# The last stage of a mixture-of-experts block: where the shared output and the two routed rows are added

## The chip, the cores and the metric

One core of a Trainium2 chip runs the whole program. The metric is the device time of one execution in microseconds. Engines are named as in the profile: PE is TensorE (matmuls), PEld its weight loads, DVE is VectorE, ACT is ScalarE, POOL is GpSimd and SP is SyncE, which issues most of the DMAs.

## What is computed

The input x has 8 batches of 1024 tokens with 128 features. The first half, `x1 = x + layernorm(attention(layernorm(x)))`, is not touched by the change. The second half is a mixture of experts over `xf = layernorm(x1)`, with its result normalised again and added:

```
out = swiglu(xf, sWg, sWu, sWd)                       # the shared expert
for e in range(8):                                    # w is zero but for each token's top two experts
    out = out + w[:, e:e+1] * swiglu(xf, Wg[e], Wu[e], Wd[e])
x = x1 + (out - mean(out)) / sqrt(var(out) + 1e-5)
```

All inputs and outputs are f32.

## The kernel before, in words

The kernel has three stages. The first walks over the 8 batches with attention, the router and the shared expert. Token (p, t) of a batch lies in partition p, tile t, with 8 tiles of 128 features. For each batch the buffer `keep` holds x1 in its first 1024 columns and, from column 1024 on, the output of the shared expert (written by L825); 8 more columns hold a mean. The chosen rows are scattered to DRAM (`slots_dram`), sorted by expert.

The second stage runs 136 units of 128 rows each: load, transpose (L685), gate and up projection (L713), a product on VectorE (L1015), transposes (L691), the down projection (L698), scaling by the row's weight on ScalarE (L848), and a scatter by GpSimd to `routed_dram` (L469). There each token has two rows of 128 features next to each other, one per chosen expert, already weighted.

The third stage adds and normalises. It begins when SyncE has seen every scatter land (L387). Its parts, per batch b unless something else is said:

- `load_pair` (L375 to L378): SyncE loads the 1 MB of the batch's routed rows into a slot, a tile [128, 8 tiles, 2 rows, 128]. There are four slots, made of the memory of the expert weights `wgu_hi` and `wgu_lo`, which are not needed any more. Six loads are queued first; the others stand in SyncE's queue behind the stores of earlier batches (L389 to L394).
- `add_pair` (L479): GpSimd adds the two routed rows of every token, in place, in SBUF.
- `c_stats` (L1411): VectorE adds that sum to the shared output in `keep` (L1417), then takes the statistics of each tile (L927), aggregates them (L932) and adds epsilon (L935).
- `c_scale` (L1422): the reciprocal root by three Newton steps on VectorE (L910, L914, L917, L920), then the shift (L1428, L1432).
- the norm: ScalarE for the first `act_tiles` tiles of a batch (L885), VectorE for the others (`c_norm`, L1443), in place in `keep`.
- the last add, of x1: GpSimd for batches 0 to 5 (`add_x1`, L483), VectorE for batches 6 and 7 (`c_add`, L1451).
- `store` (L380 to L385): SyncE writes the batch out.

Batches go through the statistics in groups, `C_GROUPS` = (first batch, batches, tiles for ScalarE): three groups of two batches with all 8 tiles on ScalarE, then two groups of one batch with 5 tiles on ScalarE and 3 on VectorE. VectorE's order is written out in the loop at L1455: statistics of group g, scale of group g, with the adds of group g-1 (where VectorE does them) put in behind the shift, then its share of the norm. TensorE has nothing to do in this stage.

TensorE writes to PSUM: eight banks of 512 f32 columns, in four pairs, `bank_p`, `bank_t`, `bank_g` and `bank_h`. The second stage uses `bank_t`, `bank_g` and `bank_h`. One batch of 8 tiles takes two banks.

Of the kernel before, what the change touches and what calls it, by code (L numbers as in the profile page):

```python
# [19 lines left out]
E = 128  # L20
# [10 lines left out]
SLOTS = NE * CAP + NE * P  # L31
PADS = 2 * (NE * P + NE * P)
SLOTS_C = 4
PAIRS_FIRST = 4
C_ADD_AT = (11, 12)
POOL_ADDS = 6

C_GROUPS = ((0, 2, 8), (2, 2, 8), (4, 2, 8), (6, 1, 5), (7, 1, 5))
QU = 8
GROUPS = UNITS // QU  # L40
HALF = QU // 2
# [27 lines left out]
def program(nc, x, w_qkv, b_qkv, w_proj, b_proj, ln_scale, ln_bias, gate_w, wg, wu, wd, swg, swu, swd, out):  # L69
# [12 lines left out]
    with ctx:  # L82
# [6 lines left out]
        def sem(name):  # L89
            return ctx.enter_context(nc.semaphore(name))  # L90
# [133 lines left out]

        ring = [bank_g[0], bank_h[0], bank_g[1], bank_h[1]]


        w_loaded, sw_loaded, ew_loaded = sem("w_loaded"), sem("sw_loaded"), sem("ew_loaded")
        x_loaded = [sem("x_loaded0"), sem("x_loaded1")]
# [13 lines left out]
        ssilu, sy_sb = sem("ssilu"), sem("sy_sb")  # L243
        silu, ht_sb, y_sb = sem("silu"), sem("ht_sb"), sem("y_sb")
        y_normed = sem("y_normed")
        pool_added = sem("pool_added")

        norm_done = sem("norm_done")
        u_dve, u_act, xn_act = sem("u_dve"), sem("u_act"), sem("xn_act")
# [16 lines left out]
        y_out = [sem("y_out0"), sem("y_out1")]  # L266
        stored = sem("stored")
        pair_in = [sem(f"pair_in{i}") for i in range(SLOTS_C)]
        pair_sum, pair_read = sem("pair_sum"), sem("pair_read")

        def of(b, n, k=0):

# [38 lines left out]
        @block.sync  # L311
        def _(sp):
            def load_x(b):
                if b >= 2:
                    sp.wait_ge(x_loaded[b % 2], 16 * (b // 2))
                sp.dma_start(kept(b, 0, NT * E), x_v[b, :, :]).then_inc(x_loaded[b % 2], 16)

            load_x(0)
            sp.dma_start(wqkv[:, :], w_qkv).then_inc(w_loaded, 16)
            for i in range(3):  # L320
                sp.dma_start(bias3[i:i + 1, :], b_qkv.rearrange("(a n) -> a n", a=1)).then_inc(w_loaded, 16)
            sp.dma_start(gate_t[:, :], gate_w.rearrange("e f -> f e"), allow_slow_non_contiguous=True).then_inc(w_loaded, 16)
            sp.dma_start(ln_sc[:, :], ln_scale.rearrange("(f a) -> f a", a=1)).then_inc(w_loaded, 16)
            sp.dma_start(ln_bi[:, :], ln_bias.rearrange("(f a) -> f a", a=1)).then_inc(w_loaded, 16)
            load_x(1)
            sp.dma_start(swgu[:, 0:INTER], swg).then_inc(sw_loaded, 16)
            sp.dma_start(swgu[:, INTER:2 * INTER], swu).then_inc(sw_loaded, 16)
            sp.dma_start(swdn[:, :].rearrange("p (c n) -> p c n", c=IC), swd.rearrange("(c p) n -> p c n", p=P)).then_inc(sw_loaded, 16)

            for h in range(2):  # L330
                e = slice(h * NE // 2, (h + 1) * NE // 2)
                stage = gu_stage[:, h, :].rearrange("p (e n) -> p e n", e=NE // 2)
                sp.dma_start(stage[:, :, 0:INTER], wg[e, :, :].rearrange("e p n -> p e n")).then_inc(ew_loaded, 16)
                sp.dma_start(stage[:, :, INTER:2 * INTER], wu[e, :, :].rearrange("e p n -> p e n")).then_inc(ew_loaded, 16)
            for e in range(NE):
                sp.dma_start(wdn[:, e, :].rearrange("p (c n) -> p c n", c=IC), wd[e, :, :].rearrange("(c p) n -> p c n", p=P)).then_inc(ew_loaded, 16)

            sp.wait_ge(consts, 1)
            sp.dma_start(slots_dram[NE * CAP:SLOTS, :].rearrange("(p e) n -> p (e n)", p=P),
                         spare_rows[:, :, :].rearrange("p e n -> p (e n)")).then_inc(spare_in, 16)  # L340

            for b in range(2, B):
                if b == B - 2:
                    sp.wait_ge(w_split, 4)
                load_x(b)


            sp.wait_ge(pads_ready, 1)
            for e in range(NE):
                row = sp.value_load(pad_i[0:1, e:e + 1], min_val=0, max_val=NE * CAP - P)  # L350
                sp.dma_start(slots_dram[ds(row, P), :], pad_rows[:, e, :]).then_inc(pads_in, 16)


            sp.wait_ge(table_ready, 1)
            sp.wait_ge(pads_in, 16 * NE)
            sp.wait_ge(spare_in, 16)
            for i in range(2):
                sp.wait_ge(choice_out[i], 16 * NT * B)

            def load_unit(n, i):  # L360
                row = sp.value_load(unit_row[0:1, ds(n, 1)], min_val=0, max_val=SLOTS - P)
                sp.dma_start(xb[:, i, :], slots_dram[ds(row, P), :]).then_inc(xb_in[i // HALF], 16)

            for i in range(QU):
                load_unit(i, i)
            with sp.Fori(1, GROUPS) as j:
                for i in range(QU):
                    if i % HALF == 0:
                        sp.wait_ge(yi_sb, of(j, 2, i // HALF - 1))
                        sp.sem_inc(sp_passed, 1)  # L370
                    sp.wait_ge(xbT_ps, of(j, QU, i - QU + 1))
                    load_unit(j * QU + i, i)


            def load_pair(b):  # L375
                if b >= SLOTS_C:
                    sp.wait_ge(pair_read, b - SLOTS_C + 1)
                sp.dma_start(pair(b).rearrange("p t c n -> p (t c n)"), routed_v[b, :, :]).then_inc(pair_in[b % SLOTS_C], 16)  # L378

            def store(b):  # L380
                if b < POOL_ADDS:
                    sp.wait_ge(pool_added, b + 1)
                else:
                    sp.wait_ge(res_ready, b - POOL_ADDS + 1)
                sp.dma_start(out_v[b, :, :], kept(b, 0, NT * E)).then_inc(stored, 16)  # L385

            for i in range(2):  # L387
                sp.wait_ge(y_out[i], 16 * HALF * GROUPS)
            for b in range(SLOTS_C + 2):  # L389
                load_pair(b)  # L390
            for b in range(B):
                store(b)
                if b + SLOTS_C + 2 < B:
                    load_pair(b + SLOTS_C + 2)  # L394
            sp.wait_ge(stored, 16 * B)
# [3 lines left out]
        def _(pool):  # L399
# [71 lines left out]
            with pool.Fori(0, GROUPS) as j:  # L471
                for i in range(QU):
                    scatter_y(j * QU + i, i, j * 2 + (i // HALF + 1))


            def add_pair(b):
                pool.wait_ge(pair_in[b % SLOTS_C], 16 * (b // SLOTS_C + 1))
                pool.sem_inc(pool_passed, 1)
                g.tensor_tensor(pair(b)[:, :, 0, :], pair(b)[:, :, 0, :], pair(b)[:, :, 1, :], ALU.add).then_inc(pair_sum, 1)  # L479

            def add_x1(b):
                pool.wait_ge(y_normed, b + 1)
                g.tensor_tensor(kept(b, 0, NT * E), kept(b, 0, NT * E), kept(b, NT * E, 2 * NT * E), ALU.add).then_inc(pool_added, 1)  # L483

            for b in range(PAIRS_FIRST):
                add_pair(b)
            for b in range(POOL_ADDS):
                if b + PAIRS_FIRST < B:
                    add_pair(b + PAIRS_FIRST)
                add_x1(b)  # L490


        @block.tensor
        def _(pe):
# [236 lines left out]
            hid_t(UNITS - 1, (UNITS - 1) % 2)  # L731
            down(UNITS - 1, (UNITS - 1) % 2, e[QU - 1])


        @block.scalar
        def _(act):
# [141 lines left out]

            for g, (first, batches, act_tiles) in enumerate(C_GROUPS):
                act.wait_ge(rc_ready, g + 1)  # L880
                for h in range(batches):
                    for t in range(act_tiles):
                        y = kept(first + h, (NT + t) * E, (NT + t + 1) * E)
                        at = slice(h * NT + t, h * NT + t + 1)
                        ins = A(y, y, ACT.Identity, bias=shift[:, g % 2, at], scale=r_c[:, g % 2, at])  # L885
                    ins.then_inc(y_normed, 1)


# [1 line left out]
        def _(dv):  # L890
# [520 lines left out]
            def c_stats(g):  # L1411

                first, batches, _ = C_GROUPS[g]
                for b in range(first, first + batches):
                    dv.wait_ge(pair_sum, b + 1)
                    shared = kept(b, NT * E, 2 * NT * E).rearrange("p (t n) -> p t n", n=E)
                    v.tensor_tensor(shared, shared, pair(b)[:, :, 0, :], ALU.add).then_inc(pair_read, 1)  # L1417
                dv.wait_ge(pair_read, first + batches)
                dv.sem_inc(dve_passed, 1)
                yield from stats(lambda t: kept(first + t // NT, (NT + t % NT) * E, (NT + t % NT + 1) * E), st_c, mv_c, ve[:, 0:batches * NT], batches * NT)  # L1420

            def c_scale(g):  # L1422

# [11 lines left out]
            def c_norm(g):  # L1435
# [3 lines left out]
                for h in range(batches):  # L1439
                    for t in range(act_tiles, NT):  # L1440
                        y = kept(first + h, (NT + t) * E, (NT + t + 1) * E)
                        at = slice(h * NT + t, h * NT + t + 1)
                        inc(v.tensor_scalar(y, y, r_c[:, g % 2, at], shift[:, g % 2, at], ALU.mult, ALU.add))  # L1443

            def c_add(g, k):

# [8 lines left out]
            for g in range(len(C_GROUPS)):  # L1455
                for _ in c_stats(g):
                    pass
                if g >= 2:
                    dv.wait_ge(y_normed, C_GROUPS[g - 1][0])
                add = c_add(g - 1, normed) if g and C_GROUPS[g - 1][0] >= POOL_ADDS else iter(())  # L1460
                for i, _ in enumerate(c_scale(g)):
                    if i in C_ADD_AT:
                        next(add, None)
# [29 lines left out]
```

## Time and profile before

| | us |
|---|---|
| median of three runs | 693.29 |
| lowest, highest of them | 692.63, 696.10 |
| the profiled execution, its own time | 694.27 |
| span of the profiled execution, first to last instruction | 692.5 |
| busy in the span: PE, DVE, ACT, POOL | 457.8, 397.7, 325.8, 307.5 |
| mean granted TensorE clock (1.00 is 2.4 GHz, 0.50 is 1.2 GHz) | 0.868 |

All times in the views are microseconds from the start of the span, mean durations are in ns. A row of the order of time stands for one or more neighbouring instructions of an engine: start, time that they take together, engine, line, operation, output and inputs, and their number. Brackets at its end give the idle time of the engine before it and what ended that. The lines of a view that groups instructions have number, total busy time and mean of one.

### The profile page before, as it was taken

How to read it: one execution, taken by the hardware profiler on the slowest of the kernel's cores; microseconds unless marked ns; L12 is line 12 of the kernel's file. 1: busy time of each engine (PE TensorE's matmuls, PEld its weight loads, DVE VectorE, ACT ScalarE, POOL GpSimd, SP SyncE). 2: the span in 40 equal slices, each digit the busy share in tenths (PEclk: the TensorE clock that was granted, in tenths of full speed). 3: DMA queues.
4: the chain of work that ended last, by engine and by line, in shares of the span. 5: the costliest groups of instructions: out<-in, count | busy, mean ns of one | idle time of the engine just before them, and what ended most of it. 6: DMA issues, size and time to landing. Idle time of an engine off the chain costs nothing.

```text
span 692.5 us, 11763 instructions
## 1 busy us (share of the span) xinstructions
PE 457.8 (66%) x2573; PEld 337.3 (49%) x2574; DVE 397.7 (57%) x1756; ACT 325.8 (47%) x882; POOL 307.5 (44%) x325
## 2 busy tenths in 40 slices
PE   0648898687868686516606998998989988950000
PEld 0336565455546565314304776776767766740000
DVE  4787888486858585915402444444444444426997
ACT  2234556254545453112203666666666665740462
POOL 3700034344444444344571555555555544547551
PEclk9888999799989998756956999999999999985555
DMA  8500000011111110111212222222222222228513
GB/s 267 194 33 0 1 27 30 31 35 35 35 33 33 34 36 30 36 34 35 68 60 56 77 85 76 77 76 77 81 76 81 79 77 76 68 75 325 180 63 121
DMA packets 39142, 50.47 MB, mean 73 GB/s; under 512 B 8515, under 2 KB 31686, under 8 KB 38086
## 3 DMA queue, kind: packets, MB, share of 16 engines
q1 hardware_dynamic: 30662, 31.74, 14.8%
q0 software_dynamic: 8448, 18.37, 7.4%
q8 instruction: 12, 0.20, 0.1%
q14 instruction: 20, 0.16, 0.1%
HBM read 26.36 MB, written 23.72 MB: 72 GB/s over the span
## 4 chain that ended last, share of the span: by engine, by line
PE 34%; DMA 21%; issue 14%; DVE 14%; POOL 12%; ACT 4%; SPq 0%; another core or an unknown queue 0%; POOLq 0%; ACTq 0%; DVEq 0%
DMA slots_dram<-u_row,slot_i 19%; PE bank_h L698 12%; PE bank_g L713 11%; POOL slots_dram L459 10%; PE bank_h L691 5%; DVE st_c L927 2%; PE bank_t L685 2%; DVE keep L1417 2%; POOL routed_dram L469 1%; ACT hidT L760 1%; PE bank_p L551 1%; POOL wgu_hi L479 1%; DVE r_c L910 1%; DVE st_r L942 1%; DVE r_c L920 1%
## 5 line engine op out<-in xcount | busy, mean ns | idle before, releaser
L459 POOL DMA_INDIRECT slots_dram<-u_row,slot_i x128 | 123.7, 966 | 206.7 <-DMA slots_dram<-u_row,slot_i 118.6
L469 POOL DMA_INDIRECT routed_dram<-att,yi x136 | 130.6, 960 | 125.5 <-issue 62.7
L698 PE MATMUL bank_h<-wdn,hidT 128*128 x544 | 93.1, 294 | 19.6 <-ACT hidT L760 18.1
L1364 DVE TENSOR_TENSOR xbT_lo<-bank_t,xbT_hi 128x128 fp32r<-128x128 f32 x136 | 39.7, 292 | 112.0 <-ACT xbT_hi L840 87.3
L698 PEld LDWEIGHTS bank_h<-wdn,hidT 128*128 128x128 f32 x544 | 71.5, 191 | 58.8 <-issue 58.6
L1015 DVE TENSOR_TENSOR hid<-act_g,bank_g 128x256 f32<-128x256 f32 x136 | 57.3, 421 | 36.7 <-ACT act_g L756 23.8
L848 ACT ACTIVATE att<-bank_h,yw 128x128 f32<-128x128 f32 x136 | 50.0, 368 | 44.4 <-PE bank_h L698 29.7
L713 PE MATMUL bank_g<-wgu_hi,xbT_lo 128*128 x136 | 66.2, 487 | 2.2 <-issue 1.2
L756 ACT ACTIVATE act_g<-bank_g 128x256 f32<-128x256 f32 x136 | 52.5, 386 | 32.1 <-PE bank_g L713 26.6
L685 PE MATMUL bank_t<-ident,u_row 128*128 128x128 f32 x136 | 37.5, 277 | 27.8 <-DMA u_row<-slots_dram 27.8
L713 PE MATMUL bank_g<-wgu_lo,xbT_hi 128*128 x136 | 54.7, 402 | 0.0
L713 PE MATMUL bank_g<-wgu_hi,xbT_hi 128*128 x136 | 54.1, 398 | 0.0
L760 ACT ACTIVATE hidT<-bank_h 128x256 f32<-128x256 f32 x136 | 51.4, 378 | 4.9 <-PE bank_h L691 4.5
L691 PE MATMUL bank_h<-ident,hid 128*128 128x128 f32 x272 | 52.3, 274 | 0.0
L840 ACT ACTIVATE xbT_hi<-bank_t 128x128 fp32r<-128x128 f32 x136 | 37.8, 279 | 30.5 <-PE bank_t L685 29.3
L885 ACT ACTIVATE keep<-keep,shift,r_c 128x128 f32<-128x128 f32 x58 | 22.9, 479 | 48.7 <-DVE shift L1432 48.7
L598 PE MATMUL bank_t<-ident,u_row 128*128 128x128 f32 x64 | 13.2, 347 | 45.6 <-DVE u_row L1101 45.6
L551 PE MATMUL bank_p<-wqkv,xnT 128*128 128x256 f32 x128 | 38.3, 401 | 0.0
L691 PEld LDWEIGHTS bank_h<-ident,hid 128*128 128x128 f32 x272 | 34.6, 143 | 0.3 <-issue 0.2
L568 PE MATMUL bank_g<-uT,swgu 128*128 128x512 f32 x56 | 33.2, 678 | 0.0
L685 PEld LDWEIGHTS bank_t<-ident,u_row 128*128 128x128 f32 x136 | 19.3, 143 | 28.1 <-DMA u_row<-slots_dram 28.0
L550 PE MATMUL bank_p<-bias_bf,ones_bf 128*128 128x256 bf16 x64 | 18.4, 288 | 21.9 <-DVE pqT L997 14.1
(217 smaller groups left out, 984.8 us busy)
## 6 DMA issues: line engine op xcount, KB each, us to landing
u_row<-slots_dram SPq DMA_DIRECT2D x136, 72.0 KB
keep<-in_L_attn_x SPq DMA_DIRECT2D x8, 512.0 KB, 4.0
wgu_hi<-routed_dram SPq DMA_DIRECT2D x4, 1024.0 KB, 5.6
wgu_lo<-routed_dram SPq DMA_DIRECT2D x4, 1024.0 KB, 8.2
out_dram<-keep SPq DMA_DIRECT2D x8, 512.0 KB, 2.6
routed_dram<-att,yi POOLq DMA_INDIRECT x136
slots_dram<-u_row,slot_i POOLq DMA_INDIRECT x128
keep<-in_L_ffn_Wg SPq DMA_DIRECT2D x2, 512.0 KB, 6.2
```

The costliest lines, as they stand in the source:

```text
L459: g.indirect_dma_start(slots_dram, bass.IndirectOffsetOnAxis(ap=slot_i[par][:, c * NT + t:c * NT + t + 1], axis=0), u_row[par][:, t, :], N ...
L469: g.indirect_dma_start(routed_dram, bass.IndirectOffsetOnAxis(ap=yi[:, i:i + 1], axis=0), yb[:, i, :], None).then_inc(y_out[i // HALF], 16)
L551: last = mm(o, xnT[:, t * P:(t + 1) * P], wqkv[:, E:3 * E], start=False, stop=True)
L685: nc.tensor.transpose(bank_t[i % 2][:, 0:E], xb[:, i % QU, 0:E], ident[:, :]).then_inc(xbT_ps, 1)
L691: last = nc.tensor.transpose(bank_h[i][:, c * P:(c + 1) * P], hid[:, i, c * P:(c + 1) * P], ident[:, :])
L698: last = mm(bank_h[i][:, INTER:INTER + E], hidT[:, i, c * P:(c + 1) * P], wdn[:, ds(e, 1), c * E:(c + 1) * E].rearrange("p e n -> p (e n)" ...
L713: last = mm(bank_g[i % 2][:, :], xbT[a][:, i % 2, :], wgu[b_][:, ds(e[i], 1), :].rearrange("p e n -> p (e n)"), start=a == 1, stop=b_ == 1)
L756: A(act_g[:, i, :], bank_g[i][:, 0:INTER], ACT.Silu).then_inc(silu, 1)
L760: A(hidT[:, i, :], bank_h[i][:, 0:INTER], ACT.Copy).then_inc(ht_sb, 1)
L848: A(yb[:, i, :], bank_h[i % 2][:, INTER:INTER + E], ACT.Copy, scale=yw[:, i:i + 1]).then_inc(y_sb, 1)
L1015: v.tensor_tensor(hid[:, i, :], act_g[:, i, :], bank_g[i][:, INTER:2 * INTER], ALU.mult).then_inc(hid_sb, 1)
L1364: v.tensor_tensor(xbT[1][:, i, :], bank_t[i][:, 0:E], xbT[0][:, i, :].bitcast(f32), ALU.subtract).then_inc(xbT_lo, 1)
```

## The change

GpSimd adds nothing any more in the last stage. TensorE does the sums: for each batch it multiplies the identity with the shared output (two matmuls of 512 columns, `start=True`) and then with the first and the second routed row of every token (four matmuls, `start=False`), all into the same two PSUM banks. The batch's six f32 matmuls leave the sum of the three in PSUM. Statistics (L927) and both norms (L885, L1443) read PSUM instead of `keep`; the norms still write to `keep`. VectorE's add at L1417 is gone, and VectorE does the last add of x1 for all eight batches. In the two single-batch groups ScalarE takes 4 tiles and VectorE 4, so that the two read different banks.

Four batches have banks at a time. The shared outputs of batches 0 to 3 are put in ahead; that of batch b from 4 on waits until batch b-4 is normalised by ScalarE. The semaphore `c_sum` counts finished banks; it releases the statistics and the slots of the loads.

```diff
-PAIRS_FIRST = 4
 C_ADD_AT = (11, 12)
-POOL_ADDS = 6
-
-C_GROUPS = ((0, 2, 8), (2, 2, 8), (4, 2, 8), (6, 1, 5), (7, 1, 5))
+
+C_GROUPS = ((0, 2, 8), (2, 2, 8), (4, 2, 8), (6, 1, 4), (7, 1, 4))
...
+        def c_bank(b):
+            return (bank_p, bank_t, bank_g, bank_h)[b % SLOTS_C]
+        def summed(b, t):
+            return c_bank(b)[t // 4][:, t % 4 * E:(t % 4 + 1) * E]
...
             def load_pair(b):
                 if b >= SLOTS_C:
-                    sp.wait_ge(pair_read, b - SLOTS_C + 1)
+                    sp.wait_ge(c_sum, 2 * (b - SLOTS_C + 1))
...
             def store(b):
-                if b < POOL_ADDS:
-                    sp.wait_ge(pool_added, b + 1)
-                else:
-                    sp.wait_ge(res_ready, b - POOL_ADDS + 1)
+                sp.wait_ge(res_ready, b + 1)
...
-            def add_pair(b):
-                pool.wait_ge(pair_in[b % SLOTS_C], 16 * (b // SLOTS_C + 1))
-                pool.sem_inc(pool_passed, 1)
-                g.tensor_tensor(pair(b)[:, :, 0, :], pair(b)[:, :, 0, :], pair(b)[:, :, 1, :], ALU.add).then_inc(pair_sum, 1)
-
-            def add_x1(b):
-                pool.wait_ge(y_normed, b + 1)
-                g.tensor_tensor(kept(b, 0, NT * E), kept(b, 0, NT * E), kept(b, NT * E, 2 * NT * E), ALU.add).then_inc(pool_added, 1)
-
-            for b in range(PAIRS_FIRST):
-                add_pair(b)
-            for b in range(POOL_ADDS):
-                if b + PAIRS_FIRST < B:
-                    add_pair(b + PAIRS_FIRST)
-                add_x1(b)
...
+            def sum_shared(b):
+
+                if b == SLOTS_C - 1:
+                    pe.wait_ge(y_sb, UNITS)
+                if b >= SLOTS_C:
+                    pe.wait_ge(y_normed, b - SLOTS_C + 1)
+                for h in range(2):
+                    mm(c_bank(b)[h][:, :], ident[:, :], kept(b, (NT + 4 * h) * E, (NT + 4 * h + 4) * E), start=True, stop=False)
+
+            def sum_pair(b):
+
+                pe.wait_ge(pair_in[b % SLOTS_C], 16 * (b // SLOTS_C + 1))
+                for h in range(2):
+                    for c in range(2):
+                        last = mm(c_bank(b)[h][:, :], ident[:, :], pair(b)[:, 4 * h:4 * h + 4, c, :], start=False, stop=c == 1)
+                    last.then_inc(c_sum, 1)
+
+            for b in range(SLOTS_C):
+                sum_shared(b)
+            sum_pair(0)
+            for b in range(1, B):
+                sum_pair(b)
+                if b + SLOTS_C - 1 < B:
+                    sum_shared(b + SLOTS_C - 1)
...
-                        ins = A(y, y, ACT.Identity, bias=shift[:, g % 2, at], scale=r_c[:, g % 2, at])
+                        ins = A(y, summed(first + h, t), ACT.Identity, bias=shift[:, g % 2, at], scale=r_c[:, g % 2, at])
...
                 for b in range(first, first + batches):
-                    dv.wait_ge(pair_sum, b + 1)
-                    shared = kept(b, NT * E, 2 * NT * E).rearrange("p (t n) -> p t n", n=E)
-                    v.tensor_tensor(shared, shared, pair(b)[:, :, 0, :], ALU.add).then_inc(pair_read, 1)
-                dv.wait_ge(pair_read, first + batches)
-                dv.sem_inc(dve_passed, 1)
-                yield from stats(lambda t: kept(first + t // NT, (NT + t % NT) * E, (NT + t % NT + 1) * E), st_c, mv_c, ve[:, 0:batches * NT], batches * NT)
+                    dv.wait_ge(c_sum, 2 * (b + 1))
+                yield from stats(lambda t: summed(first + t // NT, t % NT), st_c, mv_c, ve[:, 0:batches * NT], batches * NT)
...
-                        inc(v.tensor_scalar(y, y, r_c[:, g % 2, at], shift[:, g % 2, at], ALU.mult, ALU.add))
+                        inc(v.tensor_scalar(y, summed(first + h, t), r_c[:, g % 2, at], shift[:, g % 2, at], ALU.mult, ALU.add))
...
-                add = c_add(g - 1, normed) if g and C_GROUPS[g - 1][0] >= POOL_ADDS else iter(())
+                add = c_add(g - 1, normed) if g else iter(())
```

## Rows read from the trace of the kernel before

**Rows 1.** The chain that ended last, in order of time: start, us, what.

```profile
620.06 4.67 DMA wgu_hi<-routed_dram
```

**Rows 2.** Instructions in order of time, all engines, the last stage.

```profile
624.90 5.80 POOL L479 TENSOR_TENSOR wgu_hi<-wgu_hi 128x1024 f32<-128x1024 f32 x2 [6.52 <-DMA wgu_hi<-routed_dram]
...
634.23 3.19 DVE L927 BATCH_NORM_STATS2 st_c<-keep 128x6 f32<-128x128 f32 x16 [0.15 <-DVE keep L1417]
...
641.28 0.18 DVE L1432 TENSOR_TENSOR shift<-keep,shift 128x16 f32<-128x16 f32 x1
...
641.49 6.26 ACT L885 ACTIVATE keep<-keep,shift,r_c 128x128 f32<-128x128 f32 x16 [24.88 <-DVE shift L1432]
...
649.36 2.34 POOL L483 TENSOR_TENSOR keep<-keep 128x1024 f32<-128x1024 f32 x1
649.47 2.26 DVE L910 TENSOR_SCALAR r_c<-ve 128x16 int32<-128x16 int32 x1
...
658.70 3.19 DVE L927 BATCH_NORM_STATS2 st_c<-keep 128x6 f32<-128x128 f32 x16 [0.15 <-DVE keep L1417]
...
670.14 1.65 DVE L927 BATCH_NORM_STATS2 st_c<-keep 128x6 f32<-128x128 f32 x8 [0.16 <-DVE keep L1417]
...
678.90 0.86 DVE L1443 TENSOR_SCALAR keep<-keep,r_c,shift 128x128 f32<-128x128 f32 x3
...
681.04 1.65 DVE L927 BATCH_NORM_STATS2 st_c<-keep 128x6 f32<-128x128 f32 x8 [0.15 <-DVE keep L1417]
...
685.93 0.17 DVE L1432 TENSOR_TENSOR shift<-keep,shift 128x8 f32<-128x8 f32 x1
...
688.27 1.23 DVE L1451 TENSOR_TENSOR keep<-keep 128x1024 f32<-128x1024 f32 x1 [0.26 <-ACT keep L885]
```

**Rows 3.** TensorE in order of time: its last matmuls in the run.

```profile
615.50 0.71 PE L698 MATMUL bank_h<-wdn,hidT 128*128 x4 [0.60 <-issue]
```

**Rows 4.** TensorE in order of time: f32 matmuls of 512 columns.

```profile
319.89 1.92 PE L568 MATMUL bank_g<-uT,swgu 128*128 128x512 f32 x2
321.60 2.37 PE L589 MATMUL bank_g<-swdn,hid_s 128*128 128x128 f32 x16
...
329.35 1.02 PE L568 MATMUL bank_g<-xnT,swgu 128*128 128x512 f32 x2
330.21 1.02 PE L568 MATMUL bank_h<-xnT,swgu 128*128 128x512 f32 x2
```

**Rows 5.** Stretches: length, busy (x) of PE PEld DVE ACT POOL, clock, DMA share, GB/s.

```profile
317.00:318.00 1.00, 0.28 (x8) 0.28 (x9) 0.93 (x7) 1.00 (x1) 0.69 (x2) 0.50 0.21 74
...
322.00:323.00 1.00, 1.00 (x9) 1.00 (x8) 0.59 (x1) 0.00 (x0) 0.66 (x1) 0.77 0.17 46
...
326.00:327.00 1.00, 0.00 (x0) 0.00 (x0) 0.90 (x7) 0.00 (x0) 0.94 (x1) 1.00 0.20 74
...
371.00:372.00 1.00, 0.84 (x2) 0.75 (x3) 0.26 (x2) 0.00 (x0) 0.00 (x0) 0.50 0.34 72
...
377.00:378.00 1.00, 1.00 (x7) 0.77 (x6) 0.12 (x2) 0.83 (x3) 0.00 (x0) 0.96 0.27 74
...
617.00:620.00 3.00, 0.00 (x0) 0.00 (x0) 0.00 (x0) 0.00 (x0) 0.96 (x1) 0.90 0.11 44
```

**Rows 6.** VectorE in order of time: two instructions that read PSUM.

```profile
64.43 0.49 DVE L1041 TENSOR_TENSOR att<-bank_p,zr 128x128 f32<-128x128 f32 x2
```

**Rows 7.** Groups by line, whole run: number, busy us, mean ns, idle before.

```profile
L927 DVE BATCH_NORM_STATS2 st_c<-keep 128x6 f32<-128x128 f32 x64 | 12.9, 278 | 0.8 <-DVE keep L1417 0.8
...
L848 ACT ACTIVATE att<-bank_h,yw 128x128 f32<-128x128 f32 x136 | 50.0, 368 | 44.4 <-PE bank_h L698 29.7
...
L691 PE MATMUL bank_h<-ident,hid 128*128 128x128 f32 x272 | 52.3, 274 | 0.0
L840 ACT ACTIVATE xbT_hi<-bank_t 128x128 fp32r<-128x128 f32 x136 | 37.8, 279 | 30.5 <-PE bank_t L685 29.3
L885 ACT ACTIVATE keep<-keep,shift,r_c 128x128 f32<-128x128 f32 x58 | 22.9, 479 | 48.7 <-DVE shift L1432 48.7
```

More of the change, by code:

```diff
@@ L245, in program @@
         y_normed = sem("y_normed")
-        pool_added = sem("pool_added")
         norm_done = sem("norm_done")
@@ L268, in program @@
         pair_in = [sem(f"pair_in{i}") for i in range(SLOTS_C)]
-        pair_sum, pair_read = sem("pair_sum"), sem("pair_read")
+        c_sum = sem("c_sum")
         def of(b, n, k=0):
```

## The prediction

> **What bounds the kernel now.** I read the times first: the profiled execution took 694.27 us, its span is 692.5 us, the median of three runs is 693.29 us. What I add up on the span therefore gets 0.8 us added to stand against the median. The change touches only what comes after the routed units, so I read that stage alone. The chain of waits shows how it opens: the loads of the routed rows are issued at 620.06 and pair 0 is there 4.7 us later [rows 1]. Then the instructions in order of time: GpSimd adds pairs 0 and 1 without a gap from 624.90, so pair 1 was there by 627.3; VectorE's own adds follow, and from 634.23 on VectorE is one strand, 16 tiles of statistics, reciprocal root and shift until 641.46, then the next group at once; the third and fourth groups' statistics start at 658.70 and 670.14 [rows 2]. ScalarE and GpSimd run beside it. GpSimd still costs VectorE time: the small L910 instruction at 649.47 takes 2.26 us, and it ends with the GpSimd add begun at 649.36 [rows 2]. So the stage is bound by VectorE, with its stalls against GpSimd, and TensorE is idle in it after the last projection, from 616.2 [rows 3].
>
> **What the change does to the order.** Call S(b) the two matmuls that put batch b's shared output into two banks, P(b) the four that add its routed rows. Eight banks hold four batches. TensorE's order is S0 S1 S2 S3 P0 P1 S4 P2 S5 P3 S6 P4 S7 P5 P6 P7. S(4) waits until batch 0 has been normalised out of its banks, and P(2), though its own bank is ready, stands behind it; the statistics of group 1 need P(3). So statistics, scale, ScalarE's norm and the sums of the next group, four steps that overlap today, follow one another twice.
>
> **One matmul.** The operands are f32, and an f32 matmul with 512 columns is two instructions: the projections L568 begin one every 0.86 us at the full clock (329.35, 330.21) and every 1.71 us at half (319.89, 321.60) [rows 4]. The 48 matmuls are thus 41 us at 2.4 GHz and 82 us at 1.2 GHz. I take these for strided routed rows too; no row shows that stride.
>
> **The start.** S0 to S3 are 8 x 0.86 = 6.9 us from 616.2, done at 623.1, before pair 0 lands at 624.9; the landing hides them, and without this cover they would stand in the path with 6.9 us. P0 and P1 follow: 624.9 + 8 x 0.86 + 0.2 to finish = 632.0. Group 0's statistics start there, 2.2 us earlier than now. This asks that the clock holds over the 1.8 us between. The granted clock stayed at 1.00 (2.4 GHz) over 326 to 327 with TensorE idle, but its mean is 0.90 over 617 to 620, so it fell some 3.5 us after the last matmul [rows 5]. I take holding; had it fallen, half speed would cost some 2.7 us, and all of it at half 6.9 us.
>
> **One group after the other.** From one start of statistics to the next:
> VectorE: 634.23 to 641.46, 7.2 us [rows 2]. The tiles now lie in PSUM. Two instructions of L1041 with a PSUM operand and as many elements take 0.49 us together [rows 6]; statistics from SBUF take 0.28 each and 3.19 for 16, so two take 0.47 [rows 2, 7]. I take no extra. If each started only when the one before had ended, 16 would cost 1.3 us more. The Trainium skill's page VectorE: DVE Perf Modes, section on the TRN2 errata, prices a VectorE instruction at 120 cycles plus its elements from PSUM against 58 from SBUF; by that 64 tiles of statistics cost an estimated 4.1 us more and the total would be 712.8 us; the rows named do not show it.
> ScalarE, eight tiles of the first batch: 6.26 us for 16 is 0.39 us each from SBUF [rows 2]. A PSUM source with a pointer scale takes 0.37 (L848), a bare one 0.28 (L840), against 0.48 for L885 by itself [rows 7]; less the 0.09 by which neighbours overlap, a tile costs 0.28 (0.19 to 0.39). I take 0.28, from L848, the nearest in operands: 2.3 us.
> TensorE: S4 P2 S5 P3, 12 matmuls in one piece, since the second batch's norm ends while P2 runs. The engine has been idle for 9.6 us, so it begins at half. In two other restarts the clock came back after 4.7 us (work from 317.7, full within 322 to 323) and 5.9 us (371.2, full at 377.1) [rows 5]; I take 5.3 us. In them run 5.3 / 1.71 = 3.1 matmuls, the other 8.9 take 7.7: 13.0 us. Bounds: 10.3 all at full, 20.5 all at half.
> Three handovers at 0.1: 0.3 us. Sum 22.8 us, twice: group 2's statistics start at 632.0 + 45.7 = 677.7. Today the same two steps take 24.5 us (634.23 to 658.70). The pairs 4 and 5 are loaded as P0 and P1 end; pair 6 stands behind store 0 on SyncE's queue, issued some 8.5 us after the second statistics begin and needed 14 us later: nothing.
>
> **The tail.** P6 and P7 now run beside VectorE. It sets the end: 7.2; two adds of x1 for group 1, 2.4 (1.2 each by L1451); the 8-tile group without stalls 681.04 to 686.10, 5.1 [rows 2]; two adds, 2.4; four tiles of L1443 at 0.26 to 0.3, 1.2; the last group 5.1, its add 1.2, norms 1.2, the last add 1.2; some 0.2 of handovers. That is 27.2; from the last add's end to the span's are 3.0 us now (689.50 to 692.5), kept. So six adds come to VectorE that GpSimd did, eight adds (9.8 us at L1451's 1.23) and the stalls leave it; four of the six lie in this tail, the first two beside TensorE's burst, at nothing. Against today third to fourth statistics is 9.7 instead of 11.4, from there 20.5 instead of 22.4.
> Sum: 677.7 + 30.2 = 707.9 of span, 15.4 more than 692.5 (2.2 earlier at the start, 21.2 lost in the two steps, 3.6 won in the tail). With 0.8: **708.7 us**, 2.2% slower. Its own range: 704 with ScalarE at 0.19 (twice 0.7) and the bursts midway to their lower bound (twice 1.4), less a little; 717 with statistics that do not overlap (5.2) and the clock fallen at the start (2.7).
>
> **The rivals.** *Clock stays at half in the bursts*: both restarts shown stay at half for a third or more of a burst's 13 us; against it, both then came back, in unbroken work of this kind [rows 5]. Each burst 20.5 instead of 13.0: 708.7 + 15.0 = 723.7 us.
> *Sums run ahead of the norms* (the other side): P2 and P3 need no new bank, and if they passed S4 they would be done by 638.9, before VectorE has finished with group 0 at 639.3. Then S4 to P5 (13.0 us from 641.7) set group 2 at 654.7, the end at 654.7 + 30.2 + 0.8 = 685.7 us, faster by 1.1%. It decides once norm and sums together hold VectorE up for less than 7.9 us per step, instead of 15.6. The order in the code speaks against it, and the chance below rests on that alone. The Trainium skill, page TensorE: Matmul & The Clock Gate, Part 2 (What happens when you issue a matmul), says that only weight loads are pulled ahead while matmuls stay in program order; by that this case could not come, and no row here tests it.
> *The matmul is half as dear* because weights that are an identity go through in one instruction: the transposes do so (272 L691 records for two in each of 136 units [rows 7]), but they are another form. Start: P1 after pair 1, 627.3 + 1.7 + 0.2 = 629.2; burst 5.3 / 0.86 = 6.2 matmuls, 5.8 x 0.43 = 2.5, so 7.8; step 17.6; end 629.2 + 35.2 + 30.2 + 0.8 = 695.4 us, 0.3% above now: no change. Then the change does what it says and still wins nothing.
>
> **How the numbers follow.** 0.5% (3.5 us, the spread of the three runs) is about what a measurement can tell from no change. Forecast 0.75, half clock 0.11, half price 0.07, sums ahead 0.07. So slower 0.86, same 0.07, faster 0.07. The range 704 to 724 holds the first two.
>
> **What would show it.** Right: VectorE idle for some 15 us before the statistics of groups 1 and 2 and nowhere else; S4, P2, S5, P3 unbroken, first at 0.50 then at 1.00; two records for each 512-column matmul; no tiny VectorE instruction over 0.3 us in the stage. Wrong: statistics of group 1 starting before 648, a burst under 8 us, matmuls of P2 ahead of S4, the clock at 0.50 to the end of a burst, or the tail from group 2's statistics to the end far from 30 us.

## The result and the profile after

The change made the kernel slower: a median of 714.36 us over nine runs (711.45 to 716.95) against 694.24 us over ten runs of the kernel before beside it, a ratio of 1.028 with a 95% interval of 1.0255 to 1.0304. The profiled execution took 710.26 us, with a span of 708.5 us. It is the shortest of the runs after, so two profiles differ by 16.0 us where the medians differ by 20.1.

The yardstick below is the **stage**: from the landing of pair 0 (the start of the first instruction that uses it) to the end of the span. Before, it is 692.5 - 624.90 = 67.6 us [rows 2]; after, 708.5 - 623.94 = 84.6 us. That is 17.0 us more. Pair 0 itself lands 0.96 us earlier than before, since the routed units ended that much earlier. No part of the change acts there.

The page of the kernel after, busy time of each engine:

```profile
PE 502.5 (71%) x2669; PEld 354.0 (50%) x2670; DVE 382.6 (54%) x1756; ACT 322.5 (46%) x880; POOL 274.8 (39%) x311
```

Against the table of before, GpSimd has 33 us less to do and VectorE 15 us less, while TensorE has 45 us more. No engine but TensorE has more to do: the time went into waits. The order of time shows them (start, duration, what, idle time before). First the start of the stage and the first group:

```profile
614.55 0.71 PE L683 MATMUL bank_h<-wdn,hidT 128*128 x4 [0.60 <-issue]
615.10 1.88 PE L726 MATMUL bank_p<-keep,ident 128*128 128x512 f32 x4
...
620.25 1.88 PE L726 MATMUL bank_h<-keep,ident 128*128 128x512 f32 x4
623.94 3.70 PE L733 MATMUL bank_p<-wgu_hi,ident 128*128 128x512 f32 x8 [1.81 <-DMA wgu_hi<-routed_dram]
...
631.19 1.68 DVE L937 BATCH_NORM_STATS2 st_c<-bank_p 128x6 f32<-128x128 f32 x8 [18.57 <-PE bank_t L733]
632.79 1.66 DVE L937 BATCH_NORM_STATS2 st_c<-bank_t 128x6 f32<-128x128 f32 x8
...
636.75 0.17 DVE L927 SCALAR_TENSOR_TENSOR nt_<-nt_,ve 128x16 f32<-128x16 f32 x1
...
638.63 0.17 DVE L1438 TENSOR_TENSOR shift<-keep,shift 128x16 f32<-128x16 f32 x1
638.84 2.90 ACT L895 ACTIVATE keep<-bank_p,shift,r_c 128x128 f32<-128x128 f32 x8 [23.18 <-DVE shift L1438]
641.79 3.78 PE L726 MATMUL bank_p<-keep,ident 128*128 128x512 f32 x4 [10.72 <-ACT keep L895]
645.37 4.12 PE L733 MATMUL bank_g<-wgu_lo,ident 128*128 128x512 f32 x8
649.33 1.88 PE L726 MATMUL bank_t<-keep,ident 128*128 128x512 f32 x4
651.04 3.60 PE L733 MATMUL bank_h<-wgu_lo,ident 128*128 128x512 f32 x8
654.78 1.68 DVE L937 BATCH_NORM_STATS2 st_c<-bank_g 128x6 f32<-128x128 f32 x8 [15.98 <-PE bank_h L733]
```

L726 is S, L733 is P. S0 to S3 run from 615.10 to 622.1, while the loads are on their way, and then TensorE waits 1.81 us for pair 0. Group 0's statistics start 7.25 us after the landing, and VectorE, ScalarE and TensorE then take turns: shift at 638.63, norm at 638.84, S4 at 641.79, P2 behind it at 645.37, statistics of group 1 at 654.78. The second turn and the tail:

```profile
662.00 2.35 DVE L1457 TENSOR_TENSOR keep<-keep 128x1024 f32<-128x1024 f32 x2
662.12 2.90 ACT L895 ACTIVATE keep<-bank_g,shift,r_c 128x128 f32<-128x128 f32 x8 [17.59 <-DVE shift L1438]
665.07 3.78 PE L726 MATMUL bank_g<-keep,ident 128*128 128x512 f32 x4 [10.43 <-ACT keep L895]
...
678.36 1.68 DVE L937 BATCH_NORM_STATS2 st_c<-bank_p 128x6 f32<-128x128 f32 x8 [14.01 <-PE bank_t L733]
...
695.47 1.36 DVE L1449 TENSOR_SCALAR keep<-bank_g,r_c,shift 128x128 f32<-128x128 f32 x4
```

One step is 654.78 - 631.19 = 23.59 us, the next 678.36 - 654.78 = 23.58 us. Before, the same two steps took 24.5 us together [rows 2]. The waits of the stage say the same in sums (us in total, times, longest):

```profile
DVE st_c L937 <- PE bank_t L733: 32.6, 2, 18.6
DVE st_c L937 <- PE bank_h L733: 16.0, 1, 16.0
...
PE bank_p L726 <- ACT keep L895: 10.7, 1, 10.7
PE bank_g L726 <- ACT keep L895: 10.4, 1, 10.4
```

The first line holds the 18.57 us ahead of group 0, which the loads account for, and the 14.01 us ahead of group 2. So VectorE stood still for 16.0 + 14.0 = 30.0 us in the two steps, while TensorE for its part stood 21.1 us before S4 and S6, which wait for ScalarE's norms.

Stretches of one microsecond (length, busy share of PE, PEld, DVE, ACT, POOL, granted clock, DMA share, GB/s), after:

```profile
622.00:623.00 1.00, 0.13 (x1) 0.00 (x0) 0.00 (x0) 0.00 (x0) 0.00 (x0) 1.00 0.99 418
...
636.00:637.00 1.00, 0.00 (x0) 0.00 (x0) 0.83 (x7) 0.00 (x0) 0.00 (x0) 0.59 0.62 262
641.00:642.00 1.00, 0.21 (x1) 0.21 (x2) 0.00 (x0) 1.00 (x5) 0.00 (x0) 0.50 0.00 0
...
646.00:647.00 1.00, 1.00 (x3) 0.48 (x2) 0.00 (x0) 0.00 (x0) 0.00 (x0) 0.79 0.00 0
...
670.00:671.00 1.00, 1.00 (x3) 0.38 (x2) 0.00 (x0) 0.00 (x0) 0.00 (x0) 0.84 1.05 434
```

The clock stays at 1.00 over the gap ahead of pair 0, falls to 0.50 while VectorE has its turn, and is back at 1.00 within 646 to 647 and 670 to 671, which is 4.6 and 5.3 us after each burst began.

### The profile page after: what moved, and what is told of

It is laid out like the page before. It is cut to its first block, busy times and chain, and to the rows that moved or that the text cites. A ratio compares the mean times of both kernels' runs of the same rounds, so it can differ in the third digit from the quotient of the medians.

```text
span 708.5 us, 11933 instructions
## 1 busy us (share of the span) xinstructions
PE 502.5 (71%) x2669; PEld 354.0 (50%) x2670; DVE 382.6 (54%) x1756; ACT 322.5 (46%) x880; POOL 274.8 (39%) x311
## 4 chain that ended last, share of the span: by engine, by line
PE 37%; DMA 21%; issue 14%; POOL 11%; DVE 10%; ACT 3%; SPq 2%; POOLq 0%; another core or an unknown queue 0%; DVEq 0%; ACTq 0%
DMA slots_dram<-u_row,slot_i 19%; PE bank_h L683 11%; PE bank_g L698 11%; POOL slots_dram L461 9%; PE bank_h L676 5%; DVE st_c L937 2%; PE bank_t L670 2%; POOL routed_dram L471 1%; ACT hidT L770 1%; PE bank_p L733 1%; PE bank_p L536 1%; PE bank_t L733 1%; SPq L341 1%; DMA keep<-in_L_attn_x 1%; ACT keep L895 1%
## 5 line engine op out<-in xcount | busy, mean ns | idle before, releaser
L766 ACT ACTIVATE act_g<-bank_g 128x256 f32<-128x256 f32 x136 | 52.4, 385 | 30.7 <-PE bank_g L698 23.6
L850 ACT ACTIVATE xbT_hi<-bank_t 128x128 fp32r<-128x128 f32 x136 | 37.7, 278 | 29.8 <-PE bank_t L670 29.4
L670 PEld LDWEIGHTS bank_t<-ident,u_row 128*128 128x128 f32 x136 | 19.2, 142 | 27.9 <-DMA u_row<-slots_dram 27.8
L583 PEld LDWEIGHTS bank_t<-ident,u_row 128*128 128x128 f32 x64 | 9.1, 170 | 48.1 <-DVE u_row L1111 48.1
```

Of the source, the lines that this page charges most:

```text
L670: nc.tensor.transpose(bank_t[i % 2][:, 0:E], xb[:, i % QU, 0:E], ident[:, :]).then_inc(xbT_ps, 1)
L766: A(act_g[:, i, :], bank_g[i][:, 0:INTER], ACT.Silu).then_inc(silu, 1)
```

## The experiments

My theory: the loss is a serial strand made by TensorE's order, S4 ahead of P2, with the burst of 12 matmuls (its slow first part included) as its longest link. Rivals: the sums are simply too dear for TensorE wherever they stand; the half clock is most of the loss; or reading PSUM makes VectorE and ScalarE slower. For the gain in the tail: either the x1 adds that left GpSimd, or the L1417 adds that left VectorE.

All seven runs were on one chip where the routed units take some 10 us longer than on the first; the kernel before has a median of 704.43 us there beside the first four runs and 704.8 beside the last three. Its stage of 67.6 us is from the trace on the first chip. In the seven traces pair 0 lands between 632.39 and 636.11 us, although no edit acts ahead of it, and the medians carry that spread; the stage leaves that part out.

| run | median, us | ratio to before (95%) | stage, us |
|---|---|---|---|
| the change, again | 721.38 | 1.025 (1.022 to 1.028) | 84.7 |
| another order of the sums | 699.12 | 0.992 (0.989 to 0.995) | 60.4 |
| TensorE kept busy in the gaps | 718.71 | 1.021 (1.018 to 1.024) | 79.7 |
| one routed row less | 714.06 | 1.012 (1.006 to 1.018) | 75.85 |
| other order and other groups | 695.96 | 0.989 (0.987 to 0.991) | 56.6 |
| other order, x1 adds on GpSimd | 696.72 | 0.990 (0.987 to 0.993) | 60.05 |
| the kernel before, x1 adds on VectorE | 704.84 | 1.001 (0.999 to 1.003) | 68.0 |

### The change again

No edit: a second trace on the chip of the experiments.

> The changed kernel once more, on the chip of the experiments. In its profile the statistics of the three two-batch groups began at 631.2, 654.8 and 678.4, so a step is 23.6 us. Theory (a serial strand of VectorE 7.6, ScalarE 2.9, twelve matmuls 12.9 per step): 16 to 20 us over the kernel before; in this trace a step again lies between 23 and 25 us, and where it is longer than 23.6 the time at 0.50 within the twelve matmuls is longer by twice the difference. Rival (the lost time changes place from run to run, a transfer for instance): steps of 23.6 and the rest elsewhere.

In order of time:

```profile
634.61 3.70 PE L733 MATMUL bank_p<-wgu_hi,ident 128*128 128x512 f32 x8 [1.82 <-DMA wgu_hi<-routed_dram]
...
665.54 1.68 DVE L937 BATCH_NORM_STATS2 st_c<-bank_g 128x6 f32<-128x128 f32 x8 [16.06 <-PE bank_h L733]
...
689.16 1.68 DVE L937 BATCH_NORM_STATS2 st_c<-bank_p 128x6 f32<-128x128 f32 x8 [14.04 <-PE bank_t L733]
```

The same waits to 0.1 us, and a stage of 719.3 - 634.61 = 84.7 us. The first step is 23.7 us (from 641.85 to 665.54), the second 23.6. The medians here differ by 721.38 - 704.43 = 16.95 us, which is what the stage lost. Why the medians on the first chip differ by 3 us more stays open; the stage is the same in both traces.

### Another order of the sums

P2 and P3, whose banks already hold their shared outputs, go ahead of S4.

```diff
-            sum_pair(0)
-            for b in range(1, B):
-                sum_pair(b)
-                if b + SLOTS_C - 1 < B:
-                    sum_shared(b + SLOTS_C - 1)
+            for b in range(SLOTS_C):
+                sum_pair(b)
+            for b in range(SLOTS_C, B):
+                sum_shared(b)
+                sum_pair(b)
```

> Only TensorE's order is changed: P0 to P3 follow S0 to S3 without waiting, then S4 P4 S5 P5 S6 P6 S7 P7. Theory (the order makes the strand: P2 and P3 stand behind S4, which waits for a norm): the second group's statistics follow the first group's shift within 0.5 us (638.9 instead of 654.8), the third group's start near 654.5 after one burst, the tail stays 30.1 us, so the span ends near 685, some 7 us under the kernel before, 1.0% faster, and 23 us under the changed kernel. Rival (f32 sums on TensorE or reads from PSUM are too dear in any order): no more than half of the 24 us comes back, time over the kernel before, and VectorE still waits more than 10 us ahead of both groups.

In order of time:

```profile
632.39 3.70 PE L733 MATMUL bank_p<-wgu_hi,ident 128*128 128x512 f32 x8 [1.89 <-DMA wgu_hi<-routed_dram]
...
647.09 0.17 DVE L1438 TENSOR_TENSOR shift<-keep,shift 128x16 f32<-128x16 f32 x1
647.30 1.68 DVE L937 BATCH_NORM_STATS2 st_c<-bank_g 128x6 f32<-128x128 f32 x8
650.25 3.05 PE L726 MATMUL bank_p<-keep,ident 128*128 128x512 f32 x4 [3.86 <-ACT keep L895]
...
662.65 1.69 DVE L937 BATCH_NORM_STATS2 st_c<-bank_p 128x6 f32<-128x128 f32 x8 [5.77 <-PE bank_t L733]
```

Group 1's statistics now follow the shift of group 0 at once (647.09, 647.30), and group 2's wait 5.77 us. The stage is 692.8 - 632.39 = 60.4 us: 24.3 us shorter than in the trace above, and 7.2 us shorter than before. The same 48 matmuls, the same PSUM reads and the same adds are in it, so the order alone makes the loss. The medians point the same way: 22.3 us below the change, and 5.3 us (0.8%) below the kernel before, where 7 us and 1.0% were expected.

### TensorE kept busy in the gaps

After P1 and after P3, eleven more matmuls run whose weights are zero. They go into a bank whose sum is still open, batch 3's and then batch 5's, and add zero to it. GpSimd sets the weights to zero after its last scatter. The order stays that of the change.

```diff
+            g.memset(xn[:, 0, :], 0.0).then_inc(zero_ready, 1)
...
+            def keep_warm(bank, n):
+                pe.wait_ge(zero_ready, 1)
+                for _ in range(n):
+                    mm(bank[:, :], xn[:, 0, :], swgu[:, :], start=False, stop=False)
...
                 sum_pair(b)
+                if b in (1, 3):
+                    keep_warm((bank_h if b == 1 else bank_t)[1], 11)
```

> The changed kernel's order, with eleven further matmuls (weights of zero, into a bank of a batch whose sum is still open, so the sums stay as they are) in each of the two stretches in which TensorE waits for a norm. Theory (each burst of twelve matmuls starts at half the clock and loses 2.3 to 3 us by it): the clock stays at 1.00 through both stretches, the twelve matmuls take 10.3 us instead of 12.9, a step 21.0, and the run ends 5 us earlier than the changed kernel. Rival (the burst is long for another reason, such as waits between its matmuls): the burst stays near 12.9 us and the time the same.

In order of time, and then one stretch of the burst:

```profile
643.08 9.60 PE L741 MATMUL bank_h<-swgu,xn 128*128 128x512 f32 x22
...
653.98 1.98 PE L728 MATMUL bank_p<-keep,ident 128*128 128x512 f32 x4 [1.29 <-ACT keep L904]
```

```profile
654.00:655.00 1.00, 1.00 (x3) 0.52 (x4) 0.00 (x0) 1.00 (x4) 0.00 (x0) 1.00 0.00 0
```

Eleven matmuls are 22 records here, in 9.60 us. S4 takes 1.98 us where the change has 3.78, and each burst, from its first start to its last end, 10.6 us where it has 12.9 and 13.2. The stage is 715.8 - 636.11 = 79.7 us, 5.0 us shorter. So the half clock accounts for 5 us of a loss of 17 us, and is not most of it. The medians differ by 2.7 us only (721.38 and 718.71, with intervals that overlap), and the profiled executions by 3.4: pair 0 landed 1.5 us later in this trace (636.11 against 634.61). That the run ends 5 us earlier is shown for the stage alone.

### One routed row less

```diff
-                    for c in range(2):
-                        last = mm(..., start=False, stop=c == 1)
+                    for c in range(1):
+                        last = mm(..., start=False, stop=c == 0)
```

> Leaves out the second routed row of every token: two matmuls in place of four per batch. Theory (the columns that TensorE streams lie in the path): eight matmuls per burst, 3.1 of them in the 5.3 us at half and 4.9 at 0.86, are 9.5 us instead of 12.9; the start comes some 3 us earlier, since P1 ends 1.9 us after pair 1 is there; together 10 us under the changed kernel, still 6 to 10 us over the kernel before. Rival (the waits, not the columns, set the step): the time changes by less than 4 us.

In order of time:

```profile
650.95 3.78 PE L726 MATMUL bank_p<-keep,ident 128*128 128x512 f32 x4 [10.74 <-ACT keep L895]
654.52 2.91 PE L733 MATMUL bank_g<-wgu_lo,ident 128*128 128x512 f32 x4
...
661.01 1.68 DVE L937 BATCH_NORM_STATS2 st_c<-bank_g 128x6 f32<-128x128 f32 x8 [13.05 <-PE bank_h L733]
```

Four of the twelve matmuls of each burst are gone, and the bursts take 9.9 and 10.0 us (650.95 to 660.87, and the second). The steps are 20.7 and 20.4 us, some 3 us shorter than in the change, and the stage is 75.85 us. Group 0's statistics start 4.6 us after the landing (635.75 to 640.33) and not 7.25. What leaves the burst leaves the step: the burst lies in the path. With the expected burst of 9.5 us in place of 12.9 a step would be some 20.2 us. By the median the run is 7.3 us under the changed kernel, where 10 were expected, and 9.6 over the kernel before. The clock came back 5.6 and 5.7 us after the bursts began (0.71 granted in 656 to 657, 0.97 in 677 to 678) instead of 4.6 and 5.3. A microsecond more at half the clock costs half of one, which accounts for part of what was not saved.

### Other order and other groups

The order above, with a first group of one batch, so that VectorE begins after P0 and banks come free earlier.

```diff
...
-C_GROUPS = ((0, 2, 8), (2, 2, 8), (4, 2, 8), (6, 1, 4), (7, 1, 4))
+C_GROUPS = ((0, 1, 8), (1, 2, 8), (3, 2, 8), (5, 1, 4), (6, 1, 4), (7, 1, 4))
...
```

> The reordered kernel with other groups of batches: 1, 2, 2, 1, 1, 1 instead of 2, 2, 2, 1, 1. Measured from the landing of pair 0 to the end, the kernel before took 67.6 us, the changed one 84.6, the reordered one 60.4. Theory (in the reordered kernel VectorE still waits for TensorE twice, 7 us for P0 and P1 at the start and 5.8 us ahead of the third group, since the first norm that frees a bank waits for two batches): the first statistics begin 3.7 us after the landing instead of 7.2, S4 follows P3 almost at once at the full clock, no group waits over 1 us for TensorE, and one more group costs 2.6 us of small instructions: 57.5 us, 3 us under the reordered kernel and 1.4% under the kernel before. Rival (the extra group and the batches' chain of norms eat it): 60 to 61 us.

In order of time:

```profile
635.47 3.70 PE L733 MATMUL bank_p<-wgu_hi,ident 128*128 128x512 f32 x8 [1.82 <-DMA wgu_hi<-routed_dram]
...
639.21 1.68 DVE L937 BATCH_NORM_STATS2 st_c<-bank_p 128x6 f32<-128x128 f32 x8 [15.19 <-PE bank_p L733]
...
646.18 1.68 DVE L937 BATCH_NORM_STATS2 st_c<-bank_t 128x6 f32<-128x128 f32 x8 [1.87 <-PE bank_g L733]
...
649.31 1.88 PE L726 MATMUL bank_p<-keep,ident 128*128 128x512 f32 x4
```

S4 follows P3 without idle time (no bracket at 649.31), and VectorE waits 1.87 us once after its start, where under 1 us was expected. The stage is 692.1 - 635.47 = 56.6 us, 28.1 us shorter than the change has it and 11.0 us shorter than before. That is the shortest stage of all kernels here. By the medians it is 1.1% faster than the kernel before (0.989, 0.987 to 0.991); the next kernel's 0.990 can't be told from that.

### Other order, x1 adds on GpSimd

The order above; GpSimd adds x1 for batches 0 to 5 again, as before the change.

```diff
+POOL_ADDS = 6
...
+            def add_x1(b):
+                pool.wait_ge(y_normed, b + 1)
+                g.tensor_tensor(kept(b, 0, NT * E), kept(b, 0, NT * E), kept(b, NT * E, 2 * NT * E), ALU.add).then_inc(pool_added, 1)
...
-                add = c_add(g - 1, normed) if g else iter(())
+                add = c_add(g - 1, normed) if g and C_GROUPS[g - 1][0] >= POOL_ADDS else iter(())
```

> The reordered kernel with GpSimd adding x1 for batches 0 to 5, as before the change, in 2.35 us each; VectorE loses six adds of 1.14 us, of which four lie in its path. Theory (a VectorE instruction with two inputs in SBUF waits while GpSimd's add runs, as L910 and L920 did before): small VectorE instructions of 2 us and more come back beside the adds of batches 0, 1, 4 and 5; those of 0 and 1 are hidden in the wait for TensorE, those of 4 and 5 cost 2 to 4 us: 58 to 60 us from the landing of pair 0 to the end, against 60.4. Rival (the stalls came from VectorE's adds to the shared output and the pair adds alone, not from the adds of x1): no instruction over 0.4 us in the scale steps and 56 us.

In order of time, GpSimd and VectorE:

```profile
653.83 2.35 POOL L484 TENSOR_TENSOR keep<-keep 128x1024 f32<-128x1024 f32 x1 [0.43 <-ACT keep L907]
653.88 2.33 DVE L939 SCALAR_TENSOR_TENSOR nt_<-nt_,ve 128x16 f32<-128x16 f32 x1
...
676.53 2.34 POOL L484 TENSOR_TENSOR keep<-keep 128x1024 f32<-128x1024 f32 x1 [0.45 <-ACT keep L907]
676.54 2.35 DVE L939 SCALAR_TENSOR_TENSOR nt_<-nt_,ve 128x8 f32<-128x8 f32 x1
```

VectorE is rid of six adds of 1.2 us, and the stage is only 0.35 us shorter (60.05, where 58 to 60 were expected). The adds came back as stalls: an instruction of VectorE that takes 0.17 us by itself (L927 of the change, 636.75, of the larger size) takes 2.33 and 2.35 us, and ends with GpSimd's add. The trace has two more such, of 2.22 and 0.74 us. The expectation speaks of instructions with two inputs; but L910, which took 2.26 us in the kernel before [rows 2], has one. Whether GpSimd or VectorE adds x1 makes no difference here that the runs can show (0.990 and 0.992, with intervals that overlap).

### The kernel before, x1 adds on VectorE

This is an edit of the kernel before: the x1 adds leave GpSimd, the pair adds stay there.

```diff
-POOL_ADDS = 6
+POOL_ADDS = 0
...
-            for b in range(POOL_ADDS):
-                if b + PAIRS_FIRST < B:
-                    add_pair(b + PAIRS_FIRST)
-                add_x1(b)
+            for b in range(PAIRS_FIRST, B):
+                add_pair(b)
...
-                add = c_add(g - 1, normed) if g and C_GROUPS[g - 1][0] >= POOL_ADDS else iter(())
+                add = c_add(g - 1, normed) if g else iter(())
```

> The kernel before with one part of the change alone: VectorE adds x1 for all eight batches; GpSimd keeps the pair adds, TensorE does nothing. Theory: the stalls beside GpSimd's adds of x1 (two of 2.1 us, one of 2.0, one of 1.6 in the trace of before) go, some 7.8 us, and six adds of 1.2 us come, 7.0 us: the same time within 0.5%, 66 to 68 us from the landing of pair 0. So this part of the change by itself is worth nothing and the 3.6 us won in its tail are the eight adds to the shared output that went. Rival (the stalls were the larger part): 63 us or less, 0.6% faster.

In order of time:

```profile
649.14 2.34 POOL L479 TENSOR_TENSOR wgu_hi<-wgu_hi 128x1024 f32<-128x1024 f32 x1 [0.50 <-DMA wgu_hi<-routed_dram]
649.24 2.27 DVE L912 TENSOR_TENSOR nt_<-r_c 128x16 f32<-128x16 f32 x1
```

The stage is 703.0 - 634.96 = 68.0 us against 67.6 before, and the ratio is 1.001: no change. The pair adds still stall VectorE (2.27 us at 649.24), and the x1 adds that it has taken over cost what the other stalls had. So what the tail won in the change (30.1 us where before has 33.8, from 658.70 to 692.5 [rows 2]) isn't had by moving the x1 adds. It takes the sums themselves leaving VectorE and GpSimd, which is the part that this run lacks. The run above has that part without the other: its x1 adds are on GpSimd, and from group 2's statistics to the end it takes 693.2 - 663.42 = 29.8 us.

## Why the prediction was right

It forecast 708.7 us, slower by 2.2%. Measured are 714.36 us at the median, slower by 2.8%, and 710.26 us for the profiled execution; both times are in the range of 704 to 724. Step by step:

- **The start** was right: 7.25 us from landing to statistics where the sum has 7.1. S0 to S3 were hidden, and the clock held over the 1.8 us gap (1.00 in 622 to 623), so neither of the two prices named for that point was paid. That it held was less safe than the sum made it look. The row on which it rests gives a fall 3.2 us after the last matmul and not 3.5 (a mean of 0.90 over 617 to 620 leaves 0.6 us at half), and after P3 of the changed kernel the clock fell after 2.0 us.
- **One matmul** was right, for strided rows too: each is two records (x8 for the four matmuls of a P), 3.60 us for four at the full clock, that is 0.86 us from one to the next and some 0.2 to finish.
- **The two serial steps** were right as a mechanism, and 0.8 us short each: 23.6 against 22.8. The term that was mis-sized is *ScalarE, eight tiles of the first batch*: 2.3 us in the sum, 2.90 measured (638.84), 0.36 a tile where I took 0.28. I had taken L848 and an overlap of 0.09 off it, but L848 has a scale as its only other operand, where L895 has scale and bias; the measured tile lies near the upper of the bounds 0.19 and 0.39. The rows held a hint: from L840, without such an operand, to L848 with one is 0.09 us [rows 7]. The same again for the bias gives an estimate of 0.46 for one by itself and, less the 0.09 of overlap, 0.37 a tile. No run varies the operands. VectorE's term, 7.2, measured 7.6 and 7.3 (631.19 to 638.80, 654.78 to 662.08); the three handovers of the first step measured 0.23 together (0.04, 0.05 and 0.14) instead of 0.3.
- **The burst** was right: 13.0 in the sum; 12.85 (641.79 to 654.64) and 13.16 measured. The clock came back after 4.6 and 5.3 us where I took 5.3.
- **Reading PSUM** was right to be taken as nothing for the statistics: 16 of them take 3.26 us (631.19 to 634.45), against 3.19 from SBUF [rows 2]. That is 0.07 us more, so the extra time by the Trainium skill's page VectorE: DVE Perf Modes, section on the TRN2 errata, which I had put at an estimated 4.1 us for the 64 of them, does not show here. VectorE's share of the norm, which I had costed at 0.26 to 0.3 a tile, does take a little longer in the change, from PSUM: four of L1449 take 1.36 us (695.47), 0.34 each, where three of L1443 took 0.86, 0.29 each [rows 2].
- **The tail** was right: 708.5 - 678.36 = 30.1 us against 30.2, and no small instruction of VectorE takes over 0.2 us in it. The 3.6 us that it was to win are 33.8 - 30.1 = 3.7.

Together: 0.15 at the start and 1.5 in the steps, less 0.06 in the tail, make the stage 84.6 instead of 83.0 us; pair 0's earlier landing gives 1.0 of it back, and the span is 708.5 where the sum has 707.9. The rest of the distance to the median, 5.1 us, comes from which executions were profiled: that of before lies 1.0 us above its median of three, that of after 4.1 below its own. The sum has no term for this, and that the median lies in the range all the same is owed to the range's width.

**The rivals.** *Clock stays at half* fell: the clock is 0.79 and 0.84 in the stretches shown, and 1.00 behind them. *Half as dear* fell: two records per matmul. *Sums run ahead of the norms* was not what the change does: P2 starts at 645.37, behind S4 at 641.79, although in the reordered kernel P2 and P3 follow P1 directly and group 1's statistics don't wait. The Trainium skill, page TensorE: Matmul & The Clock Gate, Part 2, has matmuls in program order; the trace agrees. But that rival priced what the change could have been: 29.8 us from landing to group 2's statistics (624.9 to 654.7), and the reordered kernel measured 662.65 - 632.39 = 30.3.

With a first group of one batch the wait ahead of S4 goes too, and the stage shrinks by another 3.8 us (60.4 to 56.6); no rival of the prediction had priced that.

Not tried: the same sums with operands for which a matmul is one instruction and not two; no run prices them. In the version with the shortest stage there is nothing to win by holding the clock up: it is 1.00 from 632 to 677, and TensorE's last matmul ends at 673.8.

## What to carry to other kernels

An engine that runs in program order, as TensorE does here, makes a wait into a wait for all that stands behind it: before adding a ring of buffers, write down the order of that engine and look for work that is ready but queued behind a step that waits for the consumer. Here putting sums that were ready ahead of one that was waiting was worth 24 us of 85, and the same sums on TensorE went from 2.5% slower than the kernel before to 0.8% faster. Busy shares gave no hint of it, since VectorE, ScalarE and GpSimd all had less to do than before; the order of time of the engines, read together, did.

## What was unexpected of the hardware

- **The clock falls at different distances from the last matmul.** After P1 (done at 631.1) it is 0.59 in the stretch 636 to 637; after P3 (done at 654.6) it is already at 0.83 in 656 to 657. In the reordered kernel TensorE was idle from 646.4 to 650.25, and the clock fell only after it had begun again. First the stretch of the change, then three of the reordered kernel:

```profile
656.00:657.00 1.00, 0.00 (x0) 0.00 (x0) 1.00 (x7) 0.00 (x0) 0.00 (x0) 0.83 0.00 0
```

```profile
649.00:650.00 1.00, 0.00 (x0) 0.00 (x0) 1.00 (x6) 1.00 (x4) 0.00 (x0) 1.00 0.00 0
651.00:652.00 1.00, 1.00 (x2) 0.33 (x1) 0.97 (x15) 1.00 (x4) 0.00 (x0) 0.51 0.09 16
...
654.00:655.00 1.00, 1.00 (x3) 0.47 (x2) 0.92 (x4) 0.36 (x2) 0.00 (x0) 0.78 0.00 0
```

- **Matmuls with zero weights hold the clock**: it is 1.00 in every stretch of both bursts behind eleven of them.
- **Statistics are not stopped by GpSimd's adds**, while small instructions on SBUF operands are. In the kernel with x1 adds on GpSimd:

```profile
663.42 1.68 DVE L949 BATCH_NORM_STATS2 st_c<-bank_p 128x6 f32<-128x128 f32 x8 [5.32 <-PE bank_t L745]
663.90 2.35 POOL L484 TENSOR_TENSOR keep<-keep 128x1024 f32<-128x1024 f32 x1 [0.44 <-ACT keep L907]
```

The eight tiles beside the add take 1.68 us, as they do without one (1.68 at 631.19). Their PSUM source is not what saves them. In the kernel before, 16 tiles of statistics that read SBUF take 3.19 us at 658.70 [rows 2] beside this add, and 3.19 us as well in the last experiment, at 668.09, where GpSimd adds nothing beside them:

```profile
659.45 2.35 POOL L483 TENSOR_TENSOR keep<-keep 128x1024 f32<-128x1024 f32 x1 [3.75 <-ACT keep L885]
```

- **Norms on ScalarE follow one another a little faster from PSUM**: 16 tiles from SBUF took 6.26 us [rows 2], 0.39 each, eight from PSUM 2.90, 0.36 each, although a single one is about as long (means of 464 to 517 ns against 479 [rows 7]).
